# A Perceiver layer: sums behind the low parts, x taken by token tiles, first queries placed between projections

## The diff under test

x is loaded by four transfers with a semaphore each, its statistics are taken tile by tile, and each normalized token tile is transposed on its own, into a bank of its own. ScalarE takes the root before it casts the query weights, which it and VectorE now split in two halves, and the exponential's table is loaded after the high parts of x. The copies and subtractions that place the first queries, in a block behind the first five projection units before, now stand one behind each unit, from unit 5 on for the high and from unit 9 on for the low parts. In each step VectorE makes the sum of the row sums and the two reciprocals after the four low parts, where it made the sum ahead of them and the reciprocals behind the first.

```diff
@@ sync
-            sp.dma_start(x0[:], x_rows).then_inc(x_loaded, 16)
+            for t in range(TT):
+                sp.dma_start(x0[:, t, :], x_rows[:, t, :]).then_inc(x_loaded[t], 16)
@@ scalar
-            act.wait_ge(wq_loaded, 16)
-            nc.scalar.copy(wq_hi[:], wq_raw[:]).then_inc(wq_high, 1)
             act.wait_ge(var_ready, 1)
             nc.scalar.activation(sd[:], ve[:], ACT.Sqrt).then_inc(sd_ready, 1)
+            act.wait_ge(wq_loaded, 16)
+            for i in range(2):
+                ks = slice(i * KD // 2, (i + 1) * KD // 2)
+                nc.scalar.copy(wq_hi[:, ks, :], wq_raw[:, ks, :]).then_inc(wq_high, 1)
+            for t in range(TT):
+                act.wait_ge(xt_ready, t + 1)
+                nc.scalar.copy(xt0_hi[:, :, t * P:(t + 1) * P], ps[:, t, :].rearrange("p (k r) -> p k r", k=KD)
+                               ).then_inc(xt_high, 1)
             warm(ACT.Exp, 1)
-            for k in range(KD):
-                act.wait_ge(xt_ready, k + 1)
-                nc.scalar.copy(xt0_hi[:, k, :], ps[:, k, :]).then_inc(xt_high, 1)
...
             for c in range(CHUNKS):
-                job_high(None, c, range(UNITS[c]))
-                if c == 0:
-                    act.wait_ge(q_done, KD - 1)
...
-                    last.then_inc(qbd_high, GROUPS)
+                for k in range(UNITS[c]):
+                    job_high(None, c, [k])
+                    i = UNIT0[c] + k - UNITS[0]
...
+                    if 0 <= i < 2 * HPG:
+                        src, to, pairs, cols = first_queries(i % HPG, i // HPG)
+                        nc.scalar.copy(qbd_hi[to, pairs, cols], q_out[src, :, 0:NQ]).then_inc(first_high, 1)
@@ vector
-            dve.wait_ge(x_loaded, 16)
             for t in range(TT):
+                dve.wait_ge(x_loaded[t], 16)
                 last = nc.vector.bn_stats(stat[:, t, :], x0[:, t, :])
             step(last)
             layernorm(x0, xn0, range(TT), 1)
...
+            query_weights_low(0)
+            for t in range(TT):
+                dve.wait_ge(xt_high, t + 1)
+                cols = slice(t * P, (t + 1) * P)
+                nc.vector.tensor_tensor(xt0_lo[:, :, cols], ps[:, t, :].rearrange("p (k r) -> p k r", k=KD),
+                                        xt0_hi[:, :, cols].bitcast(F32), ALU.subtract).then_inc(xt_split, 1)
+            query_weights_low(1)
...
             for c in range(CHUNKS):
-                job_low(None, c, range(UNITS[c]))
-                if c == 0:
-                    dve.wait_ge(qbd_high, GROUPS)
...
+                for k in range(UNITS[c]):
+                    job_low(None, c, [k])
+                    i = UNIT0[c] + k - UNITS[0] - HPG
+                    if 0 <= i < 2 * HPG:
...
+                        last = nc.vector.tensor_tensor(qbd_lo[to, pairs, cols], q_out[src, :, 0:NQ],
+                                                       qbd_hi[src, pairs, cols].bitcast(F32), ALU.subtract)
...
@@ vector, softmax(b, s, ...)
-                dve.wait_ge(exp_done, 2 * n + 2)
-                nc.vector.tensor_reduce(total[:], rowsum[:], AX.X, ALU.add).then_inc(total_ready, 1)
                 for c in range(CHUNKS):
                     dve.wait_ge(pt_high, CHUNKS * n + c + 1)
...
                                             ALU.subtract).then_inc(pt_split, 1)
-                    if c == 0:
-                        dve.wait_ge(total_ready, n + 1)
-                        for h in range(2):
-                            rows = slice(h * HALF, (h + 1) * HALF)
-                            part = nc.vector.reciprocal(rinv_all[rows, h, s:s + 1], total[rows, :])
-                        part.then_inc(diag_ready, 1)
+                dve.wait_ge(exp_done, 2 * n + 2)
+                nc.vector.tensor_reduce(total[:], rowsum[:], AX.X, ALU.add).then_inc(total_ready, 1)
+                dve.wait_ge(total_ready, n + 1)
+                for h in range(2):
+                    rows = slice(h * HALF, (h + 1) * HALF)
+                    part = nc.vector.reciprocal(rinv_all[rows, h, s:s + 1], total[rows, :])
+                part.then_inc(diag_ready, 1)
@@ tensor
-            turn(xn0, 0, TT)
-            pe.wait_ge(wq_split, 1)
-            pe.wait_ge(xt_split, KD)
+            for t in range(TT):
+                pe.wait_ge(xn_ready, t + 1)
+                for k in range(KD):
+                    last = pe.transpose(ps[:, t, k * P:(k + 1) * P], xn0[:, t, k * P:(k + 1) * P], ident[:])
+                last.then_inc(xt_ready, 1)
+            pe.wait_ge(xt_split, TT)
             for m in range(KD):
                 for k in range(KD):
+                    if m == 0:
+                        pe.wait_ge(wq_split, k // 2 + 1)
```

More of the change, by code:

```diff
@@ L285, in bass_perceiver_layer_kernel @@
         moe.close()
-        x_loaded, wq_loaded, bias_loaded, wkv_loaded = sem("x_loaded"), sem("wq_loaded"), sem("bias_loaded"), sem("wkv_loaded")
+        x_loaded = [sem(f"x_loaded{t}") for t in range(TT)]
+        wq_loaded, bias_loaded, wkv_loaded = sem("wq_loaded"), sem("bias_loaded"), sem("wkv_loaded")
         ctx_loaded = [sem(f"ctx_loaded{i}") for i in range(2)]
@@ L305, in bass_perceiver_layer_kernel @@
         vector_step = sem("vector_step")
-        qbd_high, qbd_ready = sem("qbd_high"), sem("qbd_ready")
+        qbd_high, qbd_ready, first_high = sem("qbd_high"), sem("qbd_ready"), sem("first_high")
         ctx_high, ctx_split = sem("ctx_high"), sem("ctx_split")
@@ L577, in place_queries @@
                         last.then_inc(qbd_high, 1)
-                        pool.wait_ge(qbd_high, GROUPS * b + g + 1)
+                        pool.wait_ge(qbd_high, GROUPS * (b - 1) + g + 1)
                     else:
@@ L746, in _ @@
             for c in range(CHUNKS):
-                job_high(None, c, range(UNITS[c]))
-                if c == 0:
-                    act.wait_ge(q_done, KD - 1)
[L750 to L755, removed]
-                    last.then_inc(qbd_high, GROUPS)
+                for k in range(UNITS[c]):
+                    job_high(None, c, [k])
+                    i = UNIT0[c] + k - UNITS[0]
+                    if i == 0:
+                        act.wait_ge(q_done, KD - 1)
+                        act.wait_ge(pv_taken, 1)
+                        act.wait_ge(zeroed, 9)
+                    if 0 <= i < 2 * HPG:
+                        src, to, pairs, cols = first_queries(i % HPG, i // HPG)
+                        nc.scalar.copy(qbd_hi[to, pairs, cols], q_out[src, :, 0:NQ]).then_inc(first_high, 1)
             def context_high(cols):
@@ L959, in _, with query_weights_low @@
             layernorm(x0, xn0, range(TT), 1)
[L960 to L965, removed]
+            def query_weights_low(i):
+                ks = slice(i * KD // 2, (i + 1) * KD // 2)
+                dve.wait_ge(wq_high, i + 1)
+                nc.vector.tensor_tensor(wq_lo[:, ks, :], wq_raw[:, ks, :], wq_hi[:, ks, :].bitcast(F32),
+                                        ALU.subtract).then_inc(wq_split, 1)
+            query_weights_low(0)
[5 more added lines that the diff above has]
+            query_weights_low(1)
             for i, (hi, lo) in enumerate([(wk_hi, wk_lo), (wv_hi, wv_lo)]):
@@ L1052, in _ @@
             for c in range(CHUNKS):
-                job_low(None, c, range(UNITS[c]))
-                if c == 0:
-                    dve.wait_ge(qbd_high, GROUPS)
[L1056 to L1061, removed]
+                for k in range(UNITS[c]):
+                    job_low(None, c, [k])
+                    i = UNIT0[c] + k - UNITS[0] - HPG
+                    if 0 <= i < 2 * HPG:
+                        src, to, pairs, cols = first_queries(i % HPG, i // HPG)
+                        dve.wait_ge(first_high, HPG)
+                        last = nc.vector.tensor_tensor(qbd_lo[to, pairs, cols], q_out[src, :, 0:NQ],
+                                                       qbd_hi[src, pairs, cols].bitcast(F32), ALU.subtract)
+                        if i == 2 * HPG - 1:
+                            last.then_inc(qbd_ready, GROUPS)
             def context_low(cols):
```

## What the kernel has to compute

```python
def layer(x, ctx):                       # the parts that matter here
    xn = layernorm(x)
    q = heads(xn @ Wq + bq)              # 8 x 16 x 64 x 32
    k, v = heads(ctx @ Wk + bk), heads(ctx @ Wv + bv)
    p = softmax(q @ k.T / sqrt(32))      # over 1601 keys
    x = x + merge(p @ v) @ Wo + bo
    x = x + attn(layernorm(x))           # its values are padded from width 32 - 32 = 0: it adds zero
    return x + moe(layernorm(x))         # 8 experts, the top 2 of each token, hidden size 2048
```

## Baseline

| what | value |
|---|---|
| time, median of 3 runs | 1180.52 us (1179.24 to 1181.24) |
| the profiled execution's own time | 1178.61 us |
| its span in the profile | 1176.8 us |
| TensorE busy, PE | 1134.3 us, 96% |
| VectorE busy, DVE | 980.9 us, 83% |
| ScalarE busy, ACT | 728.4 us, 62% |
| GpSimd busy, POOL | 499.8 us, 42% |
| granted TensorE clock in the first four of 40 slices (29.4 us each) | 0.9, 0.8, 0.9, 0.9; then 0.9 |
| idle time of PE ahead of the scores' first matmul (L1464) | 17.6 us in 78 waits |

### Its profile

One profiled execution on the slowest core, in us unless ns is written; L12 is line 12 of the kernel. 1 busy time (PEld: TensorE's weight loads), 2 busy tenths in 40 slices (PEclk: granted clock), 3 DMA queues, 4 the chain that ended last, 5 costly groups with the idle time before them and its releaser, 6 DMA issues.

```text
span 1176.8 us, 25102 instructions
## 1 busy us (share of the span) xinstructions
PE 1134.3 (96%) x8110; PEld 1081.3 (92%) x8110; DVE 980.9 (83%) x2286; ACT 728.4 (62%) x1505; POOL 499.8 (42%) x440
## 2 busy tenths in 40 slices
PE   4899999999999999999999999998999999999996
PEld 3799999999999999999999999986999999999996
DVE  6568888888889888888888888877888888888886
ACT  3455656656565656566565656654677777777774
POOL 6356555646546564655565564351112011111111
PEclk9899999999999999999999999999999999999999
DMA  5231212122121212121212211034787887878874
GB/s 185 82 92 42 64 54 60 57 59 60 43 72 40 64 49 64 47 65 46 62 40 72 64 40 44 27 130 144 215 270 234 267 247 235 234 244 270 239 234 117
DMA packets 82062, 137.49 MB, mean 117 GB/s; under 512 B 11513, under 2 KB 36217, under 8 KB 82033
## 3 DMA queue, kind: packets, MB, share of 16 engines
q1 hardware_dynamic: 78496, 129.12, 34.7%
q0 software_dynamic: 3536, 8.00, 3.4%
HBM read 129.96 MB, written 7.14 MB: 117 GB/s over the span
## 4 chain that ended last, share of the span: by engine, by line
PE 89%; DVE 5%; ACT 3%; issue 1%; DMA 1%; DVEq 1%; POOL 0%; ACTq 0%; SPq 0%; POOLq 0%
PE ps L1580 16%; PE ps L417 13%; PE ps L419 12%; PE ps L418 12%; PE ps L1426 8%; PE ps L1483 8%; PE ps L1581 6%; PE ps L1464 5%; PE ps L1465 4%; PE ps L1573 1%; PE ps L1415 1%; ACT y_gated L890 1%; PE ps L1616 1%; DMA wq_raw<-in_wq_dram 1%; DVE k_mix L987 1%
## 5 line engine op out<-in xcount | busy, mean ns | idle before, releaser
L555 POOL TENSOR_TENSOR ctx_hi<-ctx_raw,no_query 128x1152 fp32r<-128x1152 f32 x64 | 142.9, 2233 | 297.1 <-PE ps L419 287.5
L987 DVE SCALAR_TENSOR_TENSOR k_mix<-ps,bk_sb,k_mix 64x384 fp32r<-64x384 f32 (+1 forms) x256 | 162.2, 634 | 84.4 <-ACT k_mix L727 80.5
L767 ACT ACTIVATE probs<-ps,negmax 128x1152 f32<-128x1152 f32 x64 | 78.4, 1225 | 203.9 <-DVE negmax L1085 203.9
L417 PE MATMUL ps<-wv_hi,ctx_hi 128*128 128x256 f32 (+1 forms) x624 | 181.7, 291 | 6.7 <-DVE k_mix L987 6.5
L559 POOL TENSOR_TENSOR ctx_lo<-ctx_raw,ctx_hi 128x1152 fp32r<-128x1152 f32 x64 | 179.8, 2810 | 5.0
L419 PE MATMUL ps<-wv_hi,ctx_lo 128*128 128x256 f32 (+1 forms) x624 | 175.7, 282 | 0.0
L418 PE MATMUL ps<-wv_lo,ctx_hi 128*128 128x256 f32 (+1 forms) x624 | 175.2, 281 | 0.0
L727 ACT ACTIVATE k_mix<-ps,bk_sb 64x384 fp32r<-64x384 f32 (+1 forms) x256 | 150.9, 590 | 22.7 <-PE ps L419 18.0
L1580 PE MATMUL ps<-xg_mix,w_hi 128*128 128x320 f32 x584 | 163.3, 347 | 1.1 <-DVE h_sum L1262 1.1
L1580 PE MATMUL ps<-h_mix,w_hi 128*128 128x320 f32 x576 | 161.3, 349 | 2.7 <-DVE h_mix L1268 1.9
L1098 DVE TENSOR_TENSOR pt_mix<-ps,pt_mix 128x384 fp32r<-128x384 f32 (+1 forms) x256 | 138.7, 583 | 7.0 <-ACT pt_mix L778 5.0
(11 more groups left out here) (217 smaller groups left out, 2714.4 us busy)
## 6 DMA issues: line engine op xcount, KB each, us to landing
w_raw<-in_w_dram SPq DMA_DIRECT2D x76, 1024.0 KB, 6.1
ctx_raw<-in_ctx_t_dram SPq DMA_DIRECT2D x48, 576.0 KB, 3.8
ctx_raw<-in_ctx_t_dram SPq DMA_DIRECT2D x16, 673.5 KB, 4.1
out_dram<-acc POOLq DMA_DIRECT2D x2, 1024.0 KB, 10.6
q_both<-q_scratch SPq DMA_DIRECT2D x14, 128.0 KB, 3.0
x<-in_x_dram SPq DMA_DIRECT2D x1, 1024.0 KB, 5.6
wq_raw<-in_wq_dram SPq DMA_DIRECT2D x1, 1024.0 KB, 8.1
q_scratch<-q_out SPq DMA_DIRECT2D x1, 1024.0 KB, 6.2
```

The costliest lines, as they stand in the source:

```text
L417: pe.matmul(acc_ap, a_hi, b_hi, start=start, stop=False)
L555: nc.gpsimd.tensor_tensor(ctx_hi[slot][:, :, 0:n], ctx_raw[slot][:, :, 0:n], no_query[:].rearrange("p (o i) -> p o i", o=1).broadcast_to([ ...
L987: last = nc.vector.scalar_tensor_tensor(out=k_mix[other, 2 * a + i, cols], in0=ps[rows, bank, 0:m], scalar=bk_sb[rows, a:a + 1], in1=k_mix ...
```

## On the chip

Run time stayed within half a per cent, down by 0.33%.

| what | before | after |
|---|---|---|
| time, median | 1180.52 us | 1175.74 us (1174.18 to 1177.15, 5 runs) |
| ratio to before | | 0.9967, 95% interval 0.9956 to 0.9977 |
| span of the profiled execution | 1176.8 us | 1174.0 us |
| first negmax (VectorE, step 0) | 70.16 us | 65.28 us |
| last negmax (VectorE, step 63) | 787.62 us | 785.10 us |

The kernel is faster by 4.8 us of the medians. The profiled executions place 2.8 us of it: the steps begin 4.88 us earlier, 2.36 us of that are lost between the first negmax (the negated row maxima of a step) and the last (717.46 us before, 719.82 us after), and 0.3 us are gained behind it. The profiled execution of before ran 1.9 us under its median (1178.61 us against 1180.52); that 4.88 and 4.8 are nearly equal is chance.

What follows compares the result with a forecast made beforehand. The prediction took a serial chain to bound the start and a loop of VectorE and ScalarE the steps; 4 + 6 - 4 + 1 = 7 us less gave 1173.5 us, range 1160 to 1181 us.

Steps and rivals of the forecast that it cites:

- What bounds the steps: In the 64 softmax steps: a loop of VectorE and ScalarE is the limit, 11.23 us from negmax to negmax, though TensorE looks full.
- The exposed dependence: In each step: sum and reciprocals standing together expose their dependence, an estimated 0.07 us a step, some 4 us over 60 steps.
- The loss over the steps: Over the 64 softmax steps: some 4 us lost over 60 steps, perhaps 1 us given back in the last four.
- The last four steps: At the end of the 64 softmax steps: these four, without projections, may give back 1 us.
- the rival reading: In the steps: the low parts bound TensorE, 0.4 us a step, ending near 1155 us; held less likely, no number given.
- The early root, 4 us: At the start: root ahead and transposes by token tile, query projection at 15 to 16 us, not 19.41; about 4 us saved.
- The placement, 6 us: In the first projections: first queries' copies and subtractions spread between units, most of TensorE's 5.42 us idle goes; 6 us saved.

## Looking back

### Why the prediction was right in sum and wrong in some of its terms

The forecast was 7 us less, 1173.5 us; measured were 4.8 us less, 1175.74 us. **The main cause of the outcome:** the start of the change brings the first step forward, by 4.88 us in the traced executions, of which the first queries' placement, with which TensorE's wait of 5.42 us falls to 1.9, brings 3.35 us by itself; and the sums' new place gives 2.36 us net of that back, because it lengthens the loop of VectorE and ScalarE that sets an ordinary step by 0.13 us. Both halves were run alone: the start alone took 0.9950 of the time before (1174.54 us), the sums' move alone 1.0028 (1183.79 us).

The traced pair adds up to 2.8 us, the medians to 4.8; the other 2 us lie within what executions differ by. Where ScalarE takes the first keys, five kernels with the same early root differ by up to 2.2 us (29.05 to 31.24 us). From the last negmax to the end the traces have 388.6 to 390.2 us: 389.9 or more where the granted clock was 0.93 from 800 to 850 us, 389.2 or less where it was 0.97.

*What bounds the steps* was read rightly: the forecast took a loop of VectorE and ScalarE as the limit. TensorE, busy for 96% of the span, looked like the limit, and its waits at the scores (17.6 us) looked like the price of late low parts. But from one negmax to the next 3.21 us pass until the first key subtraction (exponentials and the first key units on ScalarE), and then VectorE runs without a gap to the next negmax. In such a loop, moving an instruction from one place to another changes nothing but overlaps. After the change TensorE's waits there are halved (9.2 us), and each ordinary step is longer, not shorter.

*The exposed dependence* was mis-sized: the forecast put the cost of the sum standing directly ahead of the reciprocals, which wait for it, at 0.07 us a step, a size that no row gave; 0.13 us was measured (11.22 to 11.35 us). Ahead of the low parts, the sum was overlapped by the first of them, which does not need it and starts 0.06 us after the sum; directly ahead of its reciprocals it is followed 0.18 us after its start. With only the sum put back ahead, and the reciprocals left behind, ordinary steps took 11.22 us again, and the kernel 1170.18 us, 0.9910 of before: the step was lengthened by that dependence and not by the reciprocals' place. The Trainium skill, page "VectorE: DVE Perf Modes", section "The DRAIN you can't avoid", reports that eight copies took as long with a semaphore after each as with one after the last. No run here repeats that: the sum has its semaphore in both orders, and the 0.12 us of start-to-start time are what it cost here that the next instruction waits for it.

*The loss over the steps* was forecast as 4 us less 1 us given back at the end; it is 2.36 us, and that the two are near is luck, as two terms were missed in opposite ways. Too little was put down for the ordinary steps (0.13 us in each of 52, the longer fourth and eighth of a batch included, is 6.8 us, where 4 were forecast). And the first step of a batch was not looked at: there VectorE waited for TensorE before, and without these waits the step falls from 12.4 to 11.85 us, seven times, 4.1 us in all. The sums' move alone did the same (11.85 us), and the start alone did not (12.4 us); that TensorE comes to this step ahead by what the earlier low parts gave it is read from the waits and was not tested by itself. The last four steps, which carry no projections, give back 0.4 us where 1 was forecast. So the rival reading, that TensorE waits for the low parts, holds in one step of eight.

*The early root, 4 us.* The query projection did begin at 15.69 us, 3.7 us earlier, inside the forecast of 15 to 16 us. What the forecast left out is that part of this is lost again: up to 20 us most matmuls stood 0.43 us apart in place of 0.23, with a granted clock of 0.68 between 15 and 20 us, and the key projections started only 2.1 us earlier. At the first scores of the traced executions the early root and the tiles are worth 1.5 us beyond the placement (65.28 against 66.81 us with the placement alone; 2.6 and 3.2 us in two other kernels with the same start). By the times it is some 3 us, the whole start having taken 0.9950 and the placement alone 0.9977 of before. Without the placement the lead at the first scores was down to 0.14 us in the traced execution, behind a wait of 5.43 us and a slow clock; but that kernel, with the queries in a block again and the sums moved, took 1179.55 us, 4.2 us less than with the sums alone moved (1183.79 us). By the times the term was not far off, by the traces too large, and which of the two holds stays open.

*The placement, 6 us,* was too large by traces and times alike: by itself it brought 3.35 us at the first scores, and the time fell to 0.9977 (1176.20 us). The step that failed was that spreading the instructions leaves their cost as it was. In one block behind the first units most of them ran while GpSimd was idle; spread, four of the eight subtractions fell into GpSimd's context splits and took 1.96 to 2.35 us in place of 0.42, 7 us of VectorE's time in all. TensorE waited 1.93 us for a key unit behind them, and the granted clock fell to 0.65 from 50 to 53 us. With the queries read from PSUM all eight took 0.43 us at most beside the same splits, TensorE waited 0.54 us at most for a key unit, and the first negmax came at 60.34 us, 4.9 us ahead of the changed kernel (1.1 us of it from a start that ran faster); the kernel took 1172.53 us. The Trainium skill, page "SBUF — State Buffer", section "Who interferes with whom", says that a VectorE instruction with two inputs in SBUF contends with a GpSimd one that reads SBUF, and one with at most a single SBUF input, outside VectorE's two-port modes, does not. The changed kernel and this run agree, the ends of the long ones lying 0.27 or 0.28 us behind the end of a split.

### What to carry to other kernels

A full TensorE with short waits can stand beside a loop of two other engines that sets the pace: follow one result (here negmax) to its next instance and see which engine runs through. In that loop, do not put an instruction directly ahead of the one that needs it; an independent one between them can hide its end, and here the best order was a third one, the sum early and the reciprocals late (1170.18 us). Before spreading VectorE work over a stretch, look at what GpSimd does there, and give the spread instruction a PSUM input if it would otherwise read SBUF twice.

### What the runs showed of the hardware beyond what was expected

- A VectorE subtraction of 32x256 with both inputs in SBUF took 2.08, 1.96, 2.34 and 2.35 us in the changed kernel when it met GpSimd's split, 0.40 to 0.42 us otherwise, and 0.40 to 0.43 us beside the splits with one input in PSUM.
- Independent VectorE instructions started up to 0.09 us before the end of the one ahead; the reciprocals, which wait for the sum, started 0.03 us after its end. Not every independent pair overlaps: a value unit's subtraction behind the four key units' started 0.03 us after their end too (82.46 against 82.43 us).
- TensorE's clock gave back part of an early start: in the query projection of the changed kernel, behind a wait of 2.36 us, most matmuls up to 20 us stood 0.43 us apart, the pace that goes with a granted clock of 0.50 in the run with the queries in PSUM (16 to 19 us), where the kernel before, behind a wait of 1.61 us, had 0.23 us from the second on. The length of that wait does not explain it: with the sum ahead it was 1.40 us, and the second matmul stood 0.60 us behind the first, both longer (0.79 and 0.63 us) than any there before. What does was not tried. In three runs with the same early root (with the sums as before, with the sum alone put back ahead, and with the first queries in a block) the row of the granted clock reads 1.00 between 15 and 20 us although matmuls stand 0.43 us apart there: the pace tells the level where the row does not.
